# Causal masks added by half-array matmuls directly behind their scores, in a two-layer transformer on one core

### What does this kernel compute?

```python
scores = jnp.einsum('bhqd,bhkd->bhqk', q, k) * scale
causal = jnp.triu(jnp.ones((s, s), dtype=bool), k=1)
scores = jnp.where(causal[None, None], -jnp.inf, scores)
attn = jax.nn.softmax(scores, axis=-1)
out = jnp.einsum('bhqk,bhkd->bhqd', attn, v)
```

### What does the change do?

The mask items `sm` and `tm` are gone from the table; the mask is added inside the score item, directly behind the score pair. Order and banks of all other items are as before. On each half of the array two float32r matmuls of 64 rows, one of 128 and one of 64 columns, take the place of the 128-row matmul in bfloat16: the identity, shifted by 64 columns, times the upper or lower 64 rows of the mask. The column ranges leave out the 64 columns in which a half of the mask is zero. A program-wide preparation on GpSimd makes the shifted identity and the mask halves once.

```diff
...
-t00000 tm00000@3 stats2
-t00001 tm00001@1 y10@4 var2 pv1113 h111
-t00010 tm00010@0 n111@3
-t00011 tm00011@1 pv0000 xh2 y11@4
-t00020
-t00021 pv0001 tm00020@0 tm00021@2 s0033 sm0033@5 o10@1 load01
-t00030 s0100 tm00030@5 pv0002 sm0100@2
-t00031 tm00031@4 m001@0 s0101 pv0003 sm0101@5 h000 o11@3 out turn2@14
-t00100
-t00101 bias1 tm00100@2 tm00101@5 s0102 sm0102@0 s0103 sm0103@3 qk00@2 pv0010
-t00110 tm00110@3 s0110 sm0110@0 s0111 sm0111@5 s0112 sm0112@0
-t00111 tm00111@3 s0113 sm0113@5 s0120 sm0120@0 qk01@4
-t00120 tm00120@5 s0121
-t00121 tm00121@0 pv0011
...
+t00000@3 stats2
+t00001@1 y10@4 var2 pv1113 h111
+t00010@0 n111@3
+t00011@1 pv0000 xh2 y11@4
+t00020@0
+t00021@2 pv0001 s0033@5 o10@1 load01
+t00030@5 s0100@2 pv0002
+t00031@4 m001@0 s0101@5 pv0003 h000 o11@3 out turn2@14
+t00100@2
+t00101@5 bias1 s0102@0 s0103@3 qk00@2 pv0010
+t00110@3 s0110@0 s0111@5 s0112@0
+t00111@3 s0113@5 s0120@0 qk01@4
+t00120@5 s0121@2
+t00121@0 pv0011
...
-t11011@2 u1@1 down0@60 hid1 g2@1 u2@3 down1@52 s0000 sm0000@3 pv1100
-t11021@5 s0001 sm0001@2 s0002 sm0002@0 s0003 sm0003@3 pv1101
-t11031@5 s0010 sm0010@3 pv1102
-t11100@2 s0011 sm0011@0 s0012 sm0012@5 hid2 pv1103 n101@2 s0013 sm0013@0 h110 s0020 sm0020@3 g3@5 u3@6
...
+t11011@2 u1@1 down0@60 hid1 g2@1 u2@3 down1@52 s0000@3 pv1100
+t11021@5 s0001@2 s0002@0 s0003@3 pv1101
+t11031@5 s0010@3 pv1102
+t11100@2 s0011@0 s0012@5 hid2 pv1103 n101@2 s0013@0 h110 s0020@3 g3@5 u3@6
...
 def uses_of(item):
 
     kind, *i = item
-    if kind in ("sm", "tm") or kind in ("s", "t") and i[0]:
-        return [(i[0], kind[0], *i[1:])]
-    if kind in ("m", "n", "y"):
+    if kind in ("s", "t", "m", "n", "y"):
         return [(i[0], kind, *i[1:])]
     if kind == "turn":
         return [("x", *i, cc) for cc in range(CC)]
...
         cols = sb("cols", [P, C_COLS])
         rows = sb("rows", [P, R_COLS])
         cos_sin = sb("cos_sin", [P, 2, S])
-        identb = sb("identb", [P, P], BF16)
-        mask_q = sb("mask_q", [P, P], BF16)
-        mask_k = sb("mask_k", [P, P], BF16)
+        shifted = sb("shifted", [P, 3 * SIDE], F32R)
+        mask_q = sb("mask_q", [P, P], F32R)
+        mask_k = sb("mask_k", [P, P], F32R)
         half_neg = sb("half_neg", [P, TT])
 
 
...
                 ones = [values[:, n, :, 0:H * VW].rearrange("p t (h c) -> p t h c", c=VW)[:, :, :, HD:VW] for n in range(2)]
                 for m, v in ((q_stack[:, :, :, :].bitcast(F32), 0.0), (k_stack[:, :, :, :].bitcast(F32), 1.0),
                              (half_neg[:, :], -0.5), (xt3[:, :, :], 0.0), (values[:, :, :, :], 0.0), (ones[0], 1.0), (ones[1], 1.0), (ident[:, :], 0.0),
-                             (identb[:, :], 0.0), (mask_q[:, :], 0.0), (mask_k[:, :], 0.0)):
+                             (plain[:, :, :, :], 0.0)):
                     step(nc.gpsimd.memset(m, v))
-                for m in (ident, identb):
-                    step(nc.gpsimd.affine_select(out=m[:, :], in_=m[:, :], compare_op=ALU.not_equal, fill=1.0,
-                                                 base=0, pattern=[[-1, P]], channel_multiplier=1))
-
-                for m, sign in ((mask_q, 1), (mask_k, -1)):
-                    step(nc.gpsimd.affine_select(out=m[:, :], in_=m[:, :], compare_op=ALU.is_ge, fill=MASKED,
-                                                 base=0, pattern=[[-sign, P]], channel_multiplier=sign))
+                step(nc.gpsimd.affine_select(out=ident[:, :], in_=ident[:, :], compare_op=ALU.not_equal, fill=1.0,
+                                             base=0, pattern=[[-1, P]], channel_multiplier=1))
+
+
+                for half in range(2):
+                    for n, sign, base in ((0, 1, -half * SIDE), (1, -1, (half - 1) * SIDE)):
+                        m = plain[:, half, n, :]
+                        step(nc.gpsimd.affine_select(out=m, in_=m, compare_op=ALU.is_ge, fill=MASKED, base=base,
+                                                     pattern=[[-sign, P]], channel_multiplier=sign))
+                for half in range(2):
+                    r = slice(half * SIDE, (half + 1) * SIDE)
+                    for part in range(3):
+                        c = half if part == 1 else 1 - half
+                        step(nc.gpsimd.tensor_copy(shifted[r, part * SIDE:(part + 1) * SIDE], ident[r, c * SIDE:(c + 1) * SIDE]))
+                    step(nc.gpsimd.tensor_copy(mask_q[r, :], plain[r, half, 0, :]))
+                    step(nc.gpsimd.tensor_copy(mask_k[r, :], plain[r, half, 1, :]))
 
 
         x_in = sb("x_in", [P, TT, E])
...
                 last = nc.tensor.matmul(dst, wf[:, cc, n * P:(n + 1) * P], xt3[:, cc, :], start=cc == 0, stop=cc == CC - 1)
             return last
 
+        def mask_diagonal(banks, block, mask, parts):
+
+
+            for n_part, (top, a, n, at) in enumerate(parts):
+                for side in range(2):
+                    r = slice(side * SIDE, (side + 1) * SIDE)
+                    lhs = shifted[r, SIDE:3 * SIDE] if top else shifted[r, 0:P]
+                    c = block * P + at
+                    last = nc.tensor.matmul(banks[:, side, c:c + n], lhs, mask[r, a:a + n],
+                                            start=False, stop=n_part == 1)
+            return last
+
+        MASK_Q = ((True, 0, P, 0), (False, 0, SIDE, SIDE))
+        MASK_K = ((True, SIDE, SIDE, 0), (False, 0, P, 0))
+
         @block.tensor
         def _(pe):
             with pe.Fori(0, TURNS) as b:
...
                             r = slice(side * SIDE, side * SIDE + PARTS)
                             last = nc.tensor.matmul(pair(use)[:, side, 0:keys], q_stack[r, hf, pr, qt * P:(qt + 1) * P],
                                                     k_stack[r, hf, pr, 0:keys], start=True, stop=not causal)
-                        if not causal:
-                            last.then_inc(ring_filled, 1)
-                    elif kind == "sm":
-                        layer, hf, pr, qt = i
-                        for side in range(2):
-                            last = nc.tensor.matmul(pair((layer, "s", hf, pr, qt))[:, side, qt * P:(qt + 1) * P], identb[:, :],
-                                                    mask_q[:, :], start=False, stop=True)
+                        if causal:
+                            last = mask_diagonal(pair(use), qt, mask_q, MASK_Q)
                         last.then_inc(ring_filled, 1)
                     elif kind == "t":
                         layer, hf, g, kt, jp = i
...
                             r = slice(side * SIDE, side * SIDE + SHIFTED)
                             last = nc.tensor.matmul(pair(use)[:, side, q0:S], k_stack[r, hf, pr, kt * P:(kt + 1) * P],
                                                     q_stack[r, hf, pr, q0:S], start=True, stop=layer == 1)
-                        if layer:
-                            last.then_inc(ring_filled, 1)
-                    elif kind == "tm":
-                        layer, hf, g, kt, jp = i
-                        for side in range(2):
-                            last = nc.tensor.matmul(pair((layer, "t", hf, g, kt, jp))[:, side, kt * P:(kt + 1) * P],
-                                                    identb[:, :], mask_k[:, :], start=False, stop=True)
+                        if layer == 0:
+                            last = mask_diagonal(pair(use), kt, mask_k, MASK_K)
                         last.then_inc(ring_filled, 1)
                     elif kind == "pv":
                         layer, hf, g, kt = i
```

More of the change, by code:

```diff
@@ L9 @@
 F32R = mybir.dt.float32r
-BF16 = mybir.dt.bfloat16
 ALU = mybir.AluOpType
@@ new lines @@
+t00001@1 y10@4 var2 pv1113 h111
[11 more added lines that the diff above has]
+t00121@0 pv0011
+t00130@5 m010@0
+t00131@5 load10 n000@2 pv0012 pv0013 h001 s0122@4 s0123@0 qk10@6 qk11@4 v10@2 s0130@0 res
+t01000@3 s0131@0 s0132@5 s0133@2
@@ new lines @@
+t01001@0 v11@5 var3 n001@0
+t01010@1 pv0100 m011@6 s1000@3
+t01011@5 xh3
+t01020@2
+t01021@0 s1001@4 s1002@2 pv0101
+t01030@0
+t01031@5 s1003@0 pv0102 pv0103 h010
+t01100@5 turn3@23
+t01101@4
+t01110@2
+t01111@0 x_load xr_load stats0 var0 bias0 s1010@5 pv0110 s1011@2 n010@0
+t01120@5 xh0 s1012@3
+t01121@1 res_load
+t01130@0 turn0@56 pv0111 s1013@3
+t01131@0 s1020@0 s1021@5 c@2 s1022@3 fills0@06 load11 low_c fills1@41 s1023@2 m100@4 s1030@0 s1031@5 fills2@43 s1032@1 s1033@5 qc@4 fills3@34 s1100@0 kc@6 split00 split01 fills4@20 qr@5 pv0112 s1101@0 s1102@3 fills5@62 s1103@5 s1110@0 qs@2 pv0113 s1111@5 s1112@0 h011 kr@3 ks@4 fills6@26 n011@1 s1113@2 fills7@56 turned0 s1120@4 turned1 s1121@1 v00@6 m101@0 split10 split11
@@ L135 @@
 t11010@4 h101
-t11011@2 u1@1 down0@60 hid1 g2@1 u2@3 down1@52 s0000 sm0000@3 pv1100
+t11011@2 u1@1 down0@60 hid1 g2@1 u2@3 down1@52 s0000@3 pv1100
 t11020@0
-t11021@5 s0001 sm0001@2 s0002 sm0002@0 s0003 sm0003@3 pv1101
+t11021@5 s0001@2 s0002@0 s0003@3 pv1101
 t11030@1
-t11031@5 s0010 sm0010@3 pv1102
-t11100@2 s0011 sm0011@0 s0012 sm0012@5 hid2 pv1103 n101@2 s0013 sm0013@0 h110 s0020 sm0020@3 g3@5 u3@6
+t11031@5 s0010@3 pv1102
```

(12 more changed lines are left out.)

### What does the profiler show before the change?

How to read it: one execution, slowest core, us unless ns; L and a number is a source line. 1 busy time by engine, 2 the same in 40 slices (tenths; PEclk the granted TensorE clock), 3 DMA queues, 4 the chain that set the end, 5 groups by cost and what they waited for, 6 DMA issues and landing times. The chain is left out here.

```text
span 7535.5 us, 117561 instructions
## 1 busy us (share of the span) xinstructions
PE 6475.0 (86%) x37009; PEld 3508.4 (47%) x37009; DVE 5079.3 (67%) x8724; ACT 3339.2 (44%) x5279; POOL 1124.6 (15%) x876
## 2 busy tenths in 40 slices
PE   7999999999989999989999989999999999999322
PEld 4544454444445444545444544454455544544201
DVE  6666666666666666666666666666666666666778
ACT  3445444444444444444444444444544444444100
POOL 1111111111110111111111111011111111111000
PEclk9999999999999999999999999999999989999755
DMA  4333323233332333323223233333332323233202
GB/s 105 71 66 72 65 61 64 57 63 65 70 72 63 71 66 72 66 65 67 54 62 67 63 72 70 65 71 66 72 66 60 63 53 68 63 72 71 101 34 112
DMA packets 288895, 513.65 MB, mean 68 GB/s; under 512 B 35856, under 2 KB 91664, under 8 KB 287632
## 3 DMA queue, kind: packets, MB, share of 16 engines
q1 hardware_dynamic: 288144, 504.43, 30.6%
HBM read 303.22 MB, written 196.61 MB: 66 GB/s over the span
## 5 line engine op out<-in xcount | busy, mean ns | idle before, releaser
L839 DVE TENSOR_REDUCE neg_max<-ring 128x2 f32<-128x1024 f32 (+3 forms) x2176 | 2170.7, 1020 | 1259.0 <-PE ring L1071 865.1
L666 ACT ACTIVATE probs<-ring 128x1024 f32<-128x1024 f32 (+3 forms) x2176 | 1824.9, 864 | 1406.1 <-PE ring L1098 772.6
L1091 PE MATMUL ring<-q_stack,k_stack 50*128 50x512 f32 (+3 forms) x4352 | 936.4, 456 | 277.4 <-ACT probs L666 95.2
L1020 PE MATMUL o_bank<-probs,values 128*32 128x512 f32 (+3 forms) x8712 | 1050.1, 569 | 31.0 <-ACT probs L666 29.6
L1071 PE MATMUL ring<-k_stack,q_stack 48*128 48x512 f32 (+3 forms) x4352 | 934.0, 449 | 139.7 <-ACT probs L666 55.0
L1043 PE MATMUL ring<-xt,wf 128*128 128x512 f32 x2240 | 1016.5, 599 | 4.1 <-ACT xt L1256 0.7
L1091 PEld LDWEIGHTS ring<-q_stack,k_stack 50*128 50x128 f32 x4352 | 410.0, 197 | 938.4 <-issue 460.1
L618 POOL TENSOR_TENSOR rstd<-var_eps,half_neg 128x4 f32<-128x4 f32 x136 | 138.1, 1016 | 4438.9 <-DVE var_eps L894 4438.9
L1071 PEld LDWEIGHTS ring<-k_stack,q_stack 48*128 48x128 f32 x4352 | 404.6, 191 | 671.5 <-issue 233.4
L698 ACT ACTIVATE ring<-ring 128x512 f32<-128x512 f32 x544 | 316.6, 582 | 887.3 <-PE ring L1043 887.3
L1043 PEld LDWEIGHTS ring<-xt,wf 128*128 128x128 f32 x2240 | 414.5, 190 | 478.1 <-issue 440.9
(11 more groups left out here) (193 smaller groups left out, 9022.0 us busy)
## 6 DMA issues: line engine op xcount, KB each, us to landing
qk_dram<-qk SPq DMA_DIRECT2D x272, 512.0 KB, 3.3
q_stack<-qk_dram SPq DMA_DIRECT2D x816, 128.0 KB, 4.2
k_stack<-qk_dram SPq DMA_DIRECT2D x816, 128.0 KB, 6.9
out<-x_in SPq DMA_DIRECT2D x35, 512.0 KB, 2.9
res_dram<-xr SPq DMA_DIRECT2D x34, 512.0 KB, 11.4
x_in<-in_x SPq DMA_DIRECT2D x34, 512.0 KB, 3.5
xr<-in_x SPq DMA_DIRECT2D x34, 512.0 KB, 4.3
x_in<-res_dram SPq DMA_DIRECT2D x34, 512.0 KB, 3.3
```

The lines of the kernel that those rows point to most:

```text
L666: nc.scalar.activation(probs[:, u % 2, 2 * jp:2 * jp + 2, q0:S], pair(use)[:, :, q0:S], ACT.Exp, scale=SCALE).then_inc(freed(use), 1)
L839: nc.vector.tensor_reduce(neg_max[:, hf, g, qt, :, at], pair(use)[:, :, 0:keys], AX.X, ALU.max, negate=True).then_inc(freed(use), 1)
L1020: last = nc.tensor.matmul(o_bank[32 * j:32 * j + 32, q0:S], values[:, layer, kt, h * VW:h * VW + 32], probs[:, u % 2, j, q0:S], start=kt = ...
L1091: last = nc.tensor.matmul(pair(use)[:, side, q0:S], k_stack[r, hf, pr, kt * P:(kt + 1) * P], q_stack[r, hf, pr, q0:S], start=True, stop=la ...
```

### How long did it take before?

| | |
|---|---|
| median of 3 executions | 7516.73 us (7508.01 to 7532.43) |
| the profiled execution | 7537.31 us, span 7535.5 us |
| TensorE busy | 6475.0 us (86%) |
| VectorE busy | 5079.3 us (67%) |
| ScalarE busy | 3339.2 us (44%) |
| granted TensorE clock, mean | 0.903 |
| loop of 34 turns | up to about 7080 us |
| mask matmuls, busy | 325.5 us (`tm`) + 304.3 us (`sm`), 2176 each |

### Did it help?

Run time went up by 1.2%.

The changed kernel took 7607.44 us (median of 3 executions, 7589.31 to 7623.47) against 7516.73 us: a ratio of 1.0115, 95% interval 1.0086 to 1.0143. The profiled execution took 7589.31 us. Its mean granted clock was 0.888, that of the kernel before 0.903 (as shares of 2.4 GHz; the low level is 1.2 GHz).

The account below looks back on a forecast made before the run. TensorE was taken to bound the kernel outside the last 450 us; 5.3 us saved a turn, 180 us in 34 turns, less a quarter for waits and clock, gave 7380 us, range 7260 to 7480.

Parts of the forecast that it names:

- That TensorE bounds the loop: Outside the last 450 us TensorE, busy 86% of the span, sets the time, if PSUM buffers come free in time.
- That leaving the change of array shape saves 0.15 us a mask, and that the new mask costs 0.16 to 0.22: Mask between score pairs: shape change is about 0.15 of a pair's 0.26 us; new mask, two pairs, 0.16 to 0.22.
- the terms: Per mask: 0.18 us less with another score pair behind it, 0.1 us more before full-array work.
- That this makes 180 us: All masks of a turn: 38 x 0.18 - 15 x 0.1 = 5.3 us saved, 180 us in 34 turns.
- That a quarter of it comes back by waits and clock: Faster score pairs wait for VectorE or ScalarE to free banks, idle stretches may lower the clock: a quarter lost.
- two pairs cost 0.11 us apart: Two adjacent 128-column pairs: the second adds 0.11 us, read as float32r pairs running side by side on the two halves.
- the warning: Strongest way to slower: four narrow matmuls a mask bound by weight loads, 0.44 us a mask; slower had chance 0.07.
- The rival, weight loads that don't overlap across the halves, 7750 us: In the new masks: loads cost 0.44 us a mask, 9 us a turn, ending near 7750 us; slower had chance 0.07.

### Why was the prediction wrong?

The prediction forecast 7380 us, 137 us less than before; the kernel took 7607.44 us, 91 us more. The main cause of the loss is the granted clock: after the change TensorE runs at 1.2 GHz for 38.5 us of each turn, before for 30.4. Nearly all of the difference lies 60 to 80 us into the turn, and half of 8.1 us over 34 turns is 138 us, more than the shorter program saved (75 us from the profiled executions, some 40 us from all on record; both count half of the time at 1.2 GHz as lost). That it is the clock, and not the work of the masks, is shown by adding work: with zero columns added to every new mask, count and order of the matmuls unchanged, the kernel took 7426.87 us in place of 7607.44, the clock went from 0.888 to 0.927 and the low level from 38.5 to 18.9 us a turn. And it is the kind of mask, not its place: with whole bfloat16 masks directly behind their scores the low level took 27.6 us a turn and the kernel 7528.51 us.

- *That TensorE bounds the loop*: right, but it bounds it at two speeds. With all masks left out, TensorE's program was 6.6 us a turn shorter by the estimate that counts half of the low time as lost (181.1 against 187.7), and the turn only 5.0 (202.0 against 207.0). The waits, 24.4 us a turn against 18.7, are in that estimate already; the rest went into a clock of 0.875.
- *That leaving the change of array shape saves 0.15 us a mask, and that the new mask costs 0.16 to 0.22*: right at the full clock. Two scores with their masks and full-array work behind them took 0.91 us where they had taken 0.99, as the terms (0.18 less for one, 0.1 more for the other) say. In bfloat16, where the low level is as long as before the change, the half-array masks kept what they saved: 7431.30 us against 7525.13.
- *That this makes 180 us*: too large. The prices were all read at the full clock, and 15 to 19% of the turn (30.4 of 205.1 us before, 38.5 of 207.0 after) ran at the low one. There a 512-column pair with its mask took 1.03 us against 1.06. And the sum left out the new place: by the same estimate the kind of mask saves 3.8 us a turn (191.5 to 187.7), and the place directly behind the score, tried with whole masks, costs 1.6 (189.9 to 191.5). What is left is 2.2 us a turn, 75 us.
- *That a quarter of it comes back by waits and clock*: this is the step that failed. It allowed 45 us for both. The waits hardly moved (18.7 us a turn against 18.3), and the clock took some 130 us, more than everything that was saved. The prediction looked for the clock to fall behind idle stretches; the long fall came at the same place as before, and it was the rise that came later, with TensorE busy for 9.2 to 10 of each 10 us.
- *What is known of the later rise*: it comes with the new masks in float32r and narrow, and not with the two other forms that were tried. At the low level a new mask took 0.43 us and streamed for 0.16. With more columns in that time the kernel took 2.4% less; with identity and mask in bfloat16 (loads of 0.10 to 0.11 us in place of 0.19 to 0.23, mask 0.07 in place of 0.14 us at the full clock) it took 7431.30 us at a clock of 0.902, 1.3% less than the kernel before. The prediction had seen that two pairs cost 0.11 us apart and took it for side-by-side streaming; but 128 columns are 0.05 us at 2.4 GHz, so streaming did not set the 0.11. The weight loads are the likelier pace, and there the warning stood.
- *The rival, weight loads that don't overlap across the halves, 7750 us*: its price of 0.44 us a mask was not met at the full clock (0.14 to 0.29), only at the low level (0.43 to 0.45). The loads of the two halves did overlap: the 4352 loads of the `t` masks, of 0.232 us each or 1010 us in sum, kept the load path busy for 461.9 us. Its sum was off too: 9 us a turn are 306 us in 34 turns, which ends near 7820 us.

The Trainium skill, "TensorE: Matmul & The Clock Gate", section "Weight-path perf modes", says that a load of 128 weights that are not FP32 goes the fast way. The loads of 0.10 us in bfloat16 against 0.19 to 0.23 in float32r agree, if float32r counts as FP32 there; the page does not name it.

Open: why the clock rises earlier in the runs with wide or with bfloat16 masks. No run separates the filled time of a mask from its data type, and the kernel without any mask matmul spent the longest at the low level, 41.8 us a turn, with more waits as well. Nor do eight masks decide it: with the eight that run in the long low stretch put back as whole matmuls the kernel took 7576.38 us (7518.09 to 7622.15), a ratio to the kernel before (1.0019 to 1.0144) that overlaps the change's, and with only those eight changed it took 7518.05 us, like the kernel before.

### What carries over to other kernels?

Where TensorE sets the pace, compare the time at the low clock level of the two kernels before comparing instructions, and price a change at both levels. Compare a short matmul's time with that of its columns: here a float32r mask took 0.14 us for 0.08 us of columns at the full clock, and a bfloat16 identity and mask brought it to 0.07, so a narrower type for such constants is worth a try. Moving masks to the half-array of their scores was worth 1.2 to 1.3% here, but only in bfloat16 or with wide streams; whether wider whole masks would have gained as much in the old kernel was not run.

### What was not expected of the hardware?

- Added work made the kernel faster: up to 256 columns in place of 128 and 64, the added ones zero, ended 180 us sooner (7426.87 against 7607.44 us). The mean clock went from 0.888 to 0.927 with them.
- The kernel without any mask matmul had the lowest clock, 0.875, and was no faster than the one with masks made wide (7439.66 against 7426.87 us).
- One kernel's executions on one chip spread from 7518.09 to 7622.15 us, in the order of their mean clock (0.902 to 0.889).
- A kernel with a longer program for TensorE (191.5 us a turn against 189.9, by the estimate that counts half of the low time as lost) took no longer: whole masks directly behind their scores against their old places, ratio 1.0009 (0.9952 to 1.0066), with a mean clock of 0.912 against 0.904 in the same session.
